# A graph layer on one core: new order of work in the first 75 and the last 90 microseconds

**Profiler page.** The page is one execution under the profiler, slowest core; times in us unless marked ns, Lnnn a source line. Parts: engine busy times, 40 slices in busy tenths (PEclk is TensorE's granted clock), DMA queues, the critical chain, the costliest instruction groups (busy, mean ns, idle before and its releaser), DMA issues.

```text
span 2026.8 us, 46174 instructions
## 1 busy us (share of the span) xinstructions
PE 1975.7 (97%) x14584; PEld 1752.0 (86%) x14585; DVE 1620.2 (80%) x2412; ACT 1170.4 (58%) x1847; POOL 836.3 (41%) x828
## 2 busy tenths in 40 slices
PE   5899999999999999999999999999999999999979
PEld 4788888888888888888888888888888888888868
DVE  9788788788788878878888887887887888788775
ACT  4565565556556556656655655655665565565544
POOL 4444444444444444434444444443444444444310
PEclk8899999999999999999999999999999999999979
DMA  7456555445444444544544444444454444444322
GB/s 180 104 105 110 96 100 96 83 83 97 89 83 95 90 84 87 96 85 87 95 87 83 92 94 83 92 92 85 85 95 89 83 97 90 83 89 95 67 63 81
DMA packets 396737, 186.03 MB, mean 92 GB/s; under 512 B 363684, under 2 KB 375024, under 8 KB 396722
## 3 DMA queue, kind: packets, MB, share of 16 engines
q1 hardware_dynamic: 362962, 99.03, 27.1%
q0 software_dynamic: 31104, 84.98, 18.7%
q10 hardware_dynamic: 2656, 1.84, 0.4%
HBM read 177.95 MB, written 5.19 MB: 90 GB/s over the span
## 4 chain that ended last, share of the span: by engine, by line
PE 95%; DVE 2%; SPq 1%; ACT 1%; issue 1%; DMA 0%; DVEq 0%; ACTq 0%
PE psM L448 16%; PE psM L449 15%; PE psM L450 15%; PE psH L433 11%; PE psH L435 11%; PE psH L434 11%; PE psT L433 4%; PE psT L435 4%; PE psT L434 4%; PE psA L463 2%; PE psT L463 1%; DVE xh L891 1%; DMA xh<-in_x_dram 0%; DVE acc L990 0%; SPq L278 0%
## 5 line engine op out<-in xcount | busy, mean ns | idle before, releaser
L371 POOL DMA_INDIRECT hg<-h_rows,idx_now x648 | 784.3, 1210 | 285.2 <-issue 157.6
L448 PE MATMUL psM<-w2e_hi,hid_hi 128*128 128x256 f32 x2580 | 733.9, 284 | 8.0 <-DVE pre L758 8.0
L449 PE MATMUL psM<-w2e_lo,hid_hi 128*128 128x256 f32 x2580 | 725.3, 281 | 0.0
L450 PE MATMUL psM<-w2e_hi,hid_lo 128*128 128x256 f32 x2580 | 725.2, 281 | 0.0
L604 ACT ACTIVATE msg<-pre 128x512 f32<-128x512 f32 x322 | 203.8, 633 | 680.5 <-DVE pre L758 680.5
L448 PEld LDWEIGHTS psM<-w2e_hi,hid_hi 128*128 128x128 f32 x2580 | 487.9, 189 | 25.5 <-issue 21.7
L449 PEld LDWEIGHTS psM<-w2e_lo,hid_hi 128*128 128x128 f32 x2580 | 487.9, 189 | 3.4
L450 PEld LDWEIGHTS psM<-w2e_hi,hid_lo 128*128 128x128 f32 x2580 | 488.0, 189 | 0.0
L758 DVE TENSOR_TENSOR pre<-psM,hg 128x512 f32<-128x512 f32 x322 | 221.9, 690 | 251.7 <-PE psM L450 251.2
L768 DVE TENSOR_TENSOR msg<-msg 128x1024 f32<-128x1024 f32 x324 | 392.1, 1210 | 30.5 <-ACT msg L604 2.3
L433 PE MATMUL psH<-eT_hi,w1e_hi 128*128 128x512 f32 x972 | 387.5, 399 | 13.4 <-DVE eT_lo L733 12.9
(11 more groups left out here) (120 smaller groups left out, 1984.5 us busy)
## 6 DMA issues: line engine op xcount, KB each, us to landing
e_in<-in_edge_attr_dram SPq DMA_DIRECT2D x644, 128.0 KB, 3.8
hg<-h_rows,idx_now POOLq DMA_INDIRECT x648, 4.2
h_rows<-h_sb SPq DMA_DIRECT2D x5, 512.0 KB, 3.0
h_sb<-xh SPq DMA_DIRECT2D x16, 160.0 KB, 5.2
out_dram<-pre SPq DMA_DIRECT2D x9, 256.0 KB, 2.1
xh<-in_x_dram SPq DMA_DIRECT2D x4, 512.0 KB, 7.0
hg<-in_x_dram SPq DMA_DIRECT2D x4, 512.0 KB, 4.3
hg<-in_L_gnn_We_dram ACTq DMA_DIRECT2D x4, 128.0 KB, 2.7
```

Source lines behind the costliest of these rows:

```text
L371: pool.indirect_dma_start(out=hg[par][:, j, :], out_offset=None, in_=htab, in_offset=bass.IndirectOffsetOnAxis(ap=idx_now[par][:, j:j + 1] ...
L448: nc.tensor.matmul(ps, hid_hi[par][:, k, c], hi[:, k, :], start=(k == 0), stop=False)
L449: nc.tensor.matmul(ps, hid_hi[par][:, k, c], lo[:, k, :], start=False, stop=False)
L450: last = nc.tensor.matmul(ps, hid_lo[par][:, k, c], hi[:, k, :], start=False, stop=(k == KH - 1))
```

**Timings so far.**

- median of 3 runs: 2029.21 us (2028.44 to 2029.98)
- the profiled execution: 2028.67 us, span 2026.8 us
- busy share of the span: PE 97%, PEld 86%, DVE 80%, ACT 58%, POOL 41%
- chain that ended last: PE 95%, DVE 2%, SP's queue 1%, ACT 1%, issue 1%
- from one pair's sum (psA) to the next in that chain: 23.5 us (at 92.47 us and 115.98 us)
- stretch 200 to 1000 us: PE busy 800.0 of 800 us, DVE 644.9 us, granted clock 1.00

**Task.**

```python
h = jnp.maximum(_layernorm(x), 0.0)
e = relu(edge_feat @ We1 + be1) @ We2 + be2      # 256 -> 512 -> 256, for each edge
msg = relu(h[src] + e)
out_h = segment_sum(msg, dst, num_segments=2500)
out = relu(((1 + eps) * h + out_h) @ Wn1 + bn1) @ Wn2 + bn2   # for each node
return x + out
```

**Change tried.** At the beginning: the order of the loads changes (We2 on ScalarE's queue, x ahead of src, the node biases later); the three memsets of paddings go from VectorE to GpSimd and the memset of `acc` behind GpSimd's first work. The low part of We1 is made by VectorE instead of GpSimd. Normalising 16 of 20 tiles becomes one ScalarE instruction each (scale, shift, relu); adding be2 is VectorE's for all five groups. M1 of blocks 0 and 1 stands ahead of the transposes of src. M2 of block 1 writes other banks (`psM_early`), so that it needs no PRE(0) before it. The passes that scaled h by 1 + eps (ACC_INIT) are gone.

At the end: h's own rows are multiplied by 1 + eps and added to `acc` (OWN) by VectorE, one fifth at a time, in the last three pairs. The last two blocks are reordered (PRE and MSG_REST in halves, AGG of block 159 inside M2 of block 160), the low parts of the node weights are made by GpSimd, the first node group is transposed and split in two halves, and the last group has 452 columns in place of 512.

```diff
 (beginning, TensorE)
-            index_T(src_f, src_banks, src_float, src_T)
-            pe.wait_ge(wlo_done, 1)
-            M1(0, 0, "e", first=True)
-            M1(1, 1, "e")
-            pe.wait_ge(wlo_done, 2)
-            pe.wait_ge(src_cols, 2)
-            M2(0, 0, "e", first=True)
-            M1(2, 0, "e")
-            M2(1, 1, "e")
+            pe.wait_ge(w1lo_done, 1)
+            M1(0, 0, "e", first=True)
+            M1(1, 1, "e")
+            pe.wait_ge(dst_cols, 2)
+            index_T(src_f, src_banks, src_float, src_T)
+            pe.wait_ge(wlo_done, 1)
+            M2(0, 0, "e", first=True)
+            M1(2, 0, "e")
+            pe.wait_ge(src_cols, 2)
+            M2(1, 1, "e", first=True, to=psM_early)
...
-            with pe.Fori(0, LOOP) as i:
+            def two(i, first=False):
                 b = 2 * i + 3
+                if first:
+                    more = further(0)
                 M1(b, 1, "e")
-                M2(b - 1, 0, "e")
+                M2(b - 1, 0, "e", prev=0 if first else None)
+                if first:
+                    pe.wait_ge(pre_done, 4)
+                    AGG(0, 0)
+                    AGGX(0, 0, more)
...
 (beginning, ScalarE)
-            def RELU(g):
...
-            def ACC_INIT(g):
...
+            def NORM(g):
+                for t in range(g * J, (g + 1) * J):
+                    last = nc.scalar.activation(xh[:, t, :], xh[:, t, :], ACT.Relu, bias=shift[:, t:t + 1],
+                                                scale=rstd[:, t:t + 1])
+                last.then_inc(relu_act, 1)
...
 (beginning, VectorE)
-            for g in [*range(DVE_GROUPS, GROUPS), *range(DVE_GROUPS)]:
-                for t in range(g * J, (g + 1) * J):
-                    last = nc.vector.tensor_scalar(xh[:, t, :], xh[:, t, :], mv[:, t, 0:1], rstd[:, t:t + 1],
-                                                   ALU.subtract, ALU.mult)
+            for t in range(DVE_GROUP * J, WIN):
+                last = nc.vector.tensor_scalar(xh[:, t, :], xh[:, t, :], mv[:, t, 0:1], rstd[:, t:t + 1],
+                                               ALU.subtract, ALU.mult)
+            last.then_inc(z_done, 1)
...
+            for n, g in enumerate(ACT_GROUPS):
+                dve.wait_ge(relu_act, n + 1)
+                if n == 2:
+                    dve.wait_ge(src_T, 2)
+                to, h, b = rows_of(g)
+                nc.vector.tensor_tensor(to, h, b, ALU.add).then_inc(h_dve, 1)
+                if n == 1:
+                    E_LO(2, 0)
...
 (end, VectorE)
+            def OWN(g, sums):
+                dve.wait_ge(own_in, 16 * (P // Q) ** 2)
+                dve.wait_ge(added, sums)
+                c = slice(g * S, (g + 1) * S)
+                nc.vector.scalar_tensor_tensor(acc[:, c, :], h_own[:, c, :], ep1[:, 0:1], acc[:, c, :], ALU.mult, ALU.add
+                                                   ).then_inc(own_added, 1)
...
-            with dve.Fori(0, LOOP - 1) as i:
+            two(0, first=True)
+            with dve.Fori(1, PAIRS - 3) as i:
                 two(i)
-            two(LOOP - 1, last=True)
+            two(PAIRS - 3, own=1)
+            two(PAIRS - 2, own=3)
+            two(PAIRS - 1, own=5, last=True)
...
-            for g in range(GROUPS):
-                c = slice(g * S, (g + 1) * S)
-                nc.vector.tensor_tensor(acc[:, c, :], acc[:, c, :], h_own[:, c, :], ALU.add).then_inc(own_added, 1)
-            PRE(b - 1, b // 2, 0)
-            MSG_REST(b - 1, 0, J)
...
-            w_lo(2, e_in[0], KF, *w1["n"])
...
-            NODE_TR(0)
-            E_LO(BLOCKS, 0)
-            w_lo(3, e_in[1], KH, *w2["n"])
+            for k, done in ((0, tr_half), (1, tr_done)):
+                nc.vector.transpose(eT[:, k, :].rearrange("p (w r) -> p w r", r=Q),
+                                    acc[:, 0:S, k * Q:(k + 1) * Q]).then_inc(done, 1)
...
 (end, TensorE)
-            M1(b, 1, "e", sets=JL)
-            AGG(b - 2, 1, before)
-            M2(b - 1, 0, "e")
-            AGGX(b - 2, 1, more)
+            M1(b, 1, "e", n=JL * P)
+            M2(b - 1, 0, "e", after={1: lambda: AGG(b - 2, 1, before), 2: lambda: AGGX(b - 2, 1, more_1)})
             M2(b, 1, "e", sets=JL)
...
-                    M1(b, b % 2, "n")
+                    M1(b, b % 2, "n", n=EB if g + 1 < GROUPS else NL, halves=g == 0)
```

More of the change, by code:

```diff
@@ L68 @@
 GROUPS = WIN // J
-DVE_GROUPS = 2
-LOOP = (BLOCKS - 4) // 2
+ACT_GROUPS = (2, 3, 0, 1)
+DVE_GROUP = 4
+PAIRS = (BLOCKS - 4) // 2
 OWN_AT = 10
@@ L168, in gnn_program @@
         psM = [bank(f"psM{q}", [P, 2, F]) for q in range(2)]
-        psA = [psT[1][:, 0:PIECES * FQ].rearrange("p (c f) -> p c f", c=PIECES), bank("psA", [P, PIECES, FQ])]
-        src_banks = [psM[q][:, :, :].rearrange("p a b -> p (a b)") for q in range(2)]
-        dst_banks = [psT[k][:, :] for k in range(KF)]
+        psT.append(bank("psT_sums", [P, EB]))
+        psA = [t[:, 0:PIECES * FQ].rearrange("p (c f) -> p c f", c=PIECES) for t in psT[1:3]]
+        psM_early = [t[:, :].rearrange("p (a b) -> p a b", a=2) for t in psT[1:3]]
+        dst_banks = [psT[k][:, :] for k in range(2)]
+        src_banks = [psT[k][:, :] for k in range(1, 3)]
         x_in = [sem(f"x_in{g}") for g in range(GROUPS)]
@@ L211, in gnn_program @@
         ehi_done = sem("ehi_done")
+        tr_half = sem("tr_half")
+        ehi_half = sem("ehi_half")
+        elo_half = sem("elo_half")
         elo_done = sem("elo_done")
@@ L268, in load, with indices, x_rows @@
                                      "(s g) f -> s g f", g=per)).then_inc(e_loaded[par], 16)
-            load(0, 0)
-            sp.dma_start(src_i[:, 0, :], src[0:P * EB].rearrange("(s e) -> s e", e=EB)).then_inc(src_in, 16)
-            sp.dma_start(src_i[0:last, 1, :],
-                         src[P * EB:(BLOCKS - 1) * EB].rearrange("(s e) -> s e", e=EB)).then_inc(src_in, 16)
+            def indices(table, of, done):
+                sp.dma_start(table[:, 0, :], of[0:P * EB].rearrange("(s e) -> s e", e=EB)).then_inc(done, 16)
+                sp.wait_ge(pads_done, 3)
+                sp.dma_start(table[0:last, 1, :],
+                             of[P * EB:(BLOCKS - 1) * EB].rearrange("(s e) -> s e", e=EB)).then_inc(done, 16)
+            def x_rows(g):
+                full = min((g + 1) * EB, FULLN)
+                sp.dma_start(xh[:, g * J:full // P, :], rows(x[g * EB:full, :])).then_inc(x_in[g], 16)
+            indices(dst_i, dst, dst_in)
+            sp.dma_start(last_row(dst_i)[:, SKIP:Q, :],
+                         dst[EDGES - LEFT:EDGES].rearrange("(o s e) -> o s e", o=1, e=SL)).then_inc(dst_in, 16)
+            load(0, 0)
+            x_rows(0)
+            x_rows(1)
+            load(1, EB)
+            x_rows(2)
+            x_rows(3)
+            x_rows(4)
+            sp.dma_start(xh[0:TAILN, WIN - 1, :], x[FULLN:NODES, :]).then_inc(x_in[GROUPS - 1], 16)
+            indices(src_i, src, src_in)
             sp.dma_start(last_row(src_i),
                          src[EDGES - JL * P:EDGES].rearrange("(o s e) -> o s e", o=1, e=SL)).then_inc(src_in, 16)
-            for g in range(GROUPS):
[L277 to L283, removed]
             sp.wait_ge(win_done, 4)
             sp.dma_start(wtab.rearrange("(c p) w -> p c w", p=P), win_t[:, :, :]).then_inc(wtab_out, 16)
+            sp.wait_ge(tr_done, 1)
+            load(0, 2 * EB)
             sp.wait_ge(wtab_out, 16)
@@ L289, in _ @@
                 [P, 4 * BLOCKS])).then_inc(wrow_in, 16)
-            sp.wait_ge(tr_done, 1)
-            load(0, 2 * EB)
             sp.wait_ge(tr_done, 2)
             load(1, 3 * EB)
[L295 to L299, removed]
+            for n, g in enumerate((DVE_GROUP, *ACT_GROUPS)):
+                sp.wait_ge(h_dve, n + 1)
                 sp.dma_start(rows(htab[g * EB:(g + 1) * EB, :]), h_sb[:, g * J:(g + 1) * J, :]
@@ L314, in _ @@
                                  xh[of * Q:(of + 1) * Q, :, to * FQ:(to + 1) * FQ]).then_inc(own_in, 16)
-            with sp.Fori(OWN_AT, LOOP - 1) as i:
+            with sp.Fori(OWN_AT, PAIRS - 1) as i:
                 for par in range(2):
@@ L388, in _ @@
                                         hid_hi[0][:, m, :].bitcast(F32), ALU.subtract).then_inc(hlo_done, 1)
[L390 to L396, removed]
+            nc.gpsimd.memset(acc[:, :, :], 0.0).then_inc(acc_zero, 1)
             pool.wait_ge(src_cols, 2)
-            pool.wait_ge(wlo_done, 2)
-            pool.wait_ge(htab_out, 16 * GROUPS)
+            pool.wait_ge(w1lo_done, 1)
+            pool.wait_ge(wlo_done, 1)
             gather(0, 0, 0, wait=False)
@@ L404, in _ @@
                     gather(2 * i + 2 + par, i + 1, par)
+            w_lo(2, e_in[0], KF, *w1["n"])
+            w_lo(3, e_in[1], KH, *w2["n"])
         @block.tensor
@@ L418, in index_T, with M1 @@
                     last.then_inc(done, 1)
-            def M1(b, par, kind, first=False, sets=J):
+            def M1(b, par, kind, first=False, n=EB, halves=False):
```

(199 more changed lines are left out.)

113 lines of the change are left out of this document (49 added, 64 removed).

**Estimate beforehand.** The prediction took TensorE to bound the steady loop, with gains only at the ends where it waits: 2029 - 15 (beginning) - 8 (end) - 1 (last group) = 2005, stated as 2006 us, range 1998 to 2016.

**After the run.** The edit saved 0.59% of the run time.

The kernel after takes 2017.64 us (median of 5 runs, 2015.68 to 2018.18) against 2028.66 us (2027.37 to 2029.98): the ratio is 0.9941, 95% interval 0.9931 to 0.9952. The change is faster by 11 us, about half of the 23 forecast, and the time lies above the range of 1998 to 2016. The profiled executions have spans of 2015.4 and 2026.8 us.

The account below looks back on a forecast made before the run.

Parts of the forecast that it names:

- The allowance of 1 us for GpSimd's work beside VectorE: Whole kernel: the terms sum to 2005 us, stated as 2006 because GpSimd's work beside VectorE may stretch some of it.
- sixteen normalisations: Beginning: sixteen of the twenty normalisations take 11.5 us while VectorE sets the pace; the change gives them to ScalarE.
- The beginning gives 15 us: Beginning: old durations in the new order give a first sum at about 55 us; 15 us counted as saved.
- Part of the gain is paid back in the first pair: First pair: full pace comes some 16 us earlier, but VectorE still owes remainders, so 15 us is counted.
- The end gives 8 us: End: own rows move into three pairs, weight remainders go to GpSimd, the first node group passes in halves: 8 us.
- The shorter last node group gives 1 us: Last node group: making it shorter saves 1 us.
- The way to a slower time, another phase of the loop at 0.4 us a pair: Steady loop: each pair waits 0.4 us for VectorE, 32 us over 79 pairs, giving 2037 us; slower had chance 0.02.

**Why the prediction was wrong.**

The change was forecast to save 23 us (2006 us, range 1998 to 2016) and saved 11 (2017.6 us). **The main cause is that the change put GpSimd's work beside instructions of VectorE on the chain, and those stand still until GpSimd is done** (such a wait is called a lock-out here; the chain is the work that ended last, followed back). With four edits that only move this work or its neighbours in time (the accumulator filled early, We2's split beside VectorE's statistics, the node weights split by VectorE, a relu ahead of a rounding on ScalarE) the kernel takes 2009.3 us, a ratio of 0.9902 (0.9886 to 0.9919) to the kernel before in place of 0.9941: 8 of the missing 12 us come back. By the traces at most about 1 us of these is the relu's. What the other 4 us are is said below as far as the traces show it.

- *The allowance of 1 us for GpSimd's work beside VectorE, which "may stretch some of it".* This is the step that failed: the term was there and was mis-sized. Measured, it is some 7 to 8 us, at both ends together. At the beginning two waits stood on the chain. The remainder of block 0's edge features took 3.36 us in place of 1.21 while GpSimd split We2, and a scaling of 20 columns took 4.24 us in place of 0.18 while GpSimd filled the accumulator: 6.2 us. With the fill back at the start the span fell from 2015.4 to 2010.5 us, and with We2's split moved too to 2009.1. The sum counted old durations in the new order, and so left out what the new order set side by side.

- *The old durations held the same wait, on the chain.* The forecast took 11.5 us of VectorE's time for sixteen normalisations as their cost. Timeline of the kernel before, VectorE and GpSimd:

```profile
31.54 1.38 DVE L891 TENSOR_SCALAR xh<-xh,mv,rstd 128x256 f32<-128x256 f32 x4
...
33.97 11.52 DVE L891 TENSOR_SCALAR xh<-xh,mv,rstd 128x256 f32<-128x256 f32 x16
...
34.16 2.46 POOL L393 TENSOR_TENSOR h_sb<-xh,b2e 128x1024 f32<-128x1024 f32 x1 [3.22 <-ACT xh L614]
38.58 4.83 POOL L393 TENSOR_TENSOR h_sb<-xh,b2e 128x1024 f32<-128x1024 f32 x2 [1.96 <-ACT xh L614]
```

Four of the same form take 1.38 us, so sixteen would take 5.5. Three of the sixteen took 2.47 to 2.51 us each (the median is 0.41), one beside each of GpSimd's three additions of be2; by this estimate some 6 of the 11.5 us were waiting. The change took these waits away and put others in their place. The forecast also read VectorE as busy for nearly all of the first 75 us, while it was busy 16.75 of 25 us in the third stretch, and part of the busy time of the second was this waiting.

- *The beginning gives 15 us.* It gave 7.3 (at the second pair's sums); with the lock-outs taken away 12.8 in one trace and 12.3 in another. The shortfall lies ahead of the first message sum: forecast at about 55 us, it stood at 63.3 us (before: 65.7), and at 57.8 and 58.3 us without the lock-outs. From there to the second pair's sums the kernel gained 4.9 us more in all three traces, about what the forecast had (5 us, less 1 to be paid back). Of the 3 us that remain ahead of it, the start of block 0 is a part that the traces show: the sum had it earlier, but VectorE stood idle until the first edge features had landed at 12.4 us, and the first product stood at 20.6 us (before: 19.4), and at 18.9 and 19.5 without the lock-outs. The rest is not taken apart.

- *Part of the gain is paid back in the first pair, as VectorE still owes its remainders (1 us of 16).* This was right in kind. In the kernel after, TensorE waits 1.9 and 2.2 us there, and the granted clock falls to 0.88 between 75 and 100 us. With the early fill and We2's split beside the statistics VectorE is still the engine waited for there (3.7 us).

- *The end gives 8 us.* It gave 3.9. Moving the own rows into the last three pairs worked as forecast: TensorE is busy 50.00 of 50 us from 1850 to 1900 us, and the pairs still follow at 23.6 us. Giving the node weights' splits to GpSimd had been counted as work taken away. In fact they ran from 1937.5 to 1942.7 us, just where block 160's message is split, and that took 3.13 us; without GpSimd beside it, 1.41. The relu ahead of it also stood behind a rounding that waited for its weights. With the splits on VectorE alone the way from the last sums to the first node product was 28.8 us, with the relu ahead of the rounding alone 30.0, and with both 27.9, against 29.9 to 30.6 in three traces with neither and 34.5 in the kernel before (all by the chain of waits). So the end then gives 6.6 us; the 1.4 that lack are not taken apart, but TensorE still waits 5.0 and 4.2 us there for VectorE.

- *The shorter last node group gives 1 us.* It did not show: from the first node product to the end it is 62.5 us, before 62.3. TensorE had waited 7.8 and 4.2 us ahead of it and ran at a granted clock of 0.50 up to the stretch from 1957 to 1959 us (0.68), some 5.4 us; before, some 4.2 us (0.82 from 1968 to 1970). By an estimate from these rows, the 1.2 us more at half speed cost about 0.6 us of what the group saves. The run with the node weights' splits on VectorE bears this out: at half speed for only some 3.2 us, it took 61.2 us from the first node product to the end. No run had the old length of the group, so its worth by itself is not shown.

- *The way to a slower time, another phase of the loop at 0.4 us a pair,* did not come: 23.56 us a pair before and after, TensorE busy 800.0 of 800 us from 200 to 1000 us.

The Trainium skill, page "SBUF — State Buffer", section "Who interferes with whom", says that VectorE and GpSimd share one pair of SBUF ports as an exclusive lock, that a VectorE instruction with two SBUF inputs meets a GpSimd instruction that reads SBUF, and that copies, casts and scalings in a two-port mode meet any. The traces agree for what they hold: remainders and message pieces (two inputs) stood still beside the splits (3.36 and 3.13 us in place of 1.21 and 1.41), scalings beside the fill and beside additions (4.24 us in place of 0.18, 2.5 in place of 0.41), and the statistics (one input) took 2.71 us with a split beside them as without. No run here sets a copy or a cast apart.

**What to carry to other kernels.**

Before work goes to GpSimd, or moves within it, list what VectorE runs in that stretch: here a scaling on the chain stood still beside GpSimd's fill and additions, and a two-input instruction beside its splits, until GpSimd's instruction had ended, however short its own work was (4.24 us for a scaling of 0.18). Put GpSimd's long instructions where VectorE idles (the fill at the start cost nothing), or beside its one-input statistics (2.71 us with and without a split). A sum made of old durations in a new order holds the waits of the old neighbours and none of the new ones, so look first for instructions of one form with different durations: 0.41 and 2.5 us for the same normalisation stood in the trace of the kernel before.

**What the runs showed of the hardware.**

- Such a wait counts as busy time in the profile, not as idle time: a scaling of 20 columns showed 4.24 us of VectorE's time beside GpSimd's fill, and 0.18 us when nothing stood beside it. VectorE's share of 80% is unchanged from before to after; here the lock-out is seen by one form's longest against its usual duration (2.51 against a median of 0.41 us for the normalisations before).
- GpSimd's instruction is stretched as well: the split of We2 took 2.92 us where VectorE's remainder of We1 (two inputs, 15.99 to 17.21 us) was running as it began at 16.50, and 2.38 us beside statistics.
